# Second conditioning rows gathered in the load phase and placed before the first router; first group's values in another bank; expert read ahead of two transposes

**Profiler page.** How to read it: one execution, slowest core, us unless ns; L and a number is a source line. 1 busy time by engine, 2 the same in 40 slices (tenths; PEclk the granted TensorE clock), 3 DMA queues, 4 the chain that set the end, 5 groups by cost and what they waited for, 6 DMA issues and landing times.

```text
span 509.5 us, 7591 instructions
## 1 busy us (share of the span) xinstructions
PE 432.4 (85%) x2532; PEld 350.6 (69%) x2547; DVE 267.9 (53%) x632; ACT 193.3 (38%) x486; POOL 202.0 (40%) x221
## 2 busy tenths in 40 slices
PE   1689558999999999977799999998799999999800
PEld 0468547988989898976477777865477777777600
DVE  2787504657565575665433333569544444444447
ACT  3483410544344353325343333253344444444200
POOL 5422161112121112305355554014667777777500
PEclk9988675999999999989899999999899999999955
DMA  6860000000000000801998100110233333333266
GB/s 186 294 166 2 1 10 0 1 1 0 0 0 0 0 0 7 242 1 28 275 237 168 37 0 0 52 33 1 72 94 101 103 101 102 103 103 103 82 217 207
DMA packets 36841, 39.90 MB, mean 78 GB/s; under 512 B 5345, under 2 KB 31889, under 8 KB 36689
## 3 DMA queue, kind: packets, MB, share of 16 engines
q1 hardware_dynamic: 31649, 26.99, 19.4%
q0 software_dynamic: 5024, 12.59, 7.7%
q10 hardware_dynamic: 144, 0.00, 0.0%
HBM read 31.31 MB, written 8.26 MB: 78 GB/s over the span
## 4 chain that ended last, share of the span: by engine, by line
PE 73%; DVE 11%; DMA 5%; issue 4%; ACT 3%; POOL 3%; SPq 0%; DVEq 0%; POOLq 0%; ACTq 0%
PE qbanks L857 11%; PE bank L876 8%; PE bank L490 7%; PE bank L492 7%; PE bank L491 7%; PE bank L529 5%; PE qbanks L490 5%; PE qbanks L492 4%; PE qbanks L491 4%; DVE x L1827 3%; PE bank L520 2%; PE qbanks L847 2%; PE bank L866 2%; PE bank L546 1%; DMA wqkv<-in_L_ffn_wq 1%
## 5 line engine op out<-in xcount | busy, mean ns | idle before, releaser
L857 PE MATMUL qbanks<-w,xT 128*128 x188 | 64.9, 468 | 0.5 <-ACT xT L1188 0.5
L1386 POOL DMA_INDIRECT expert_rows<-yb,sidx x47 | 46.3, 986 | 21.1 <-DVE yb L1762 10.7
L1378 POOL DMA_INDIRECT xg<-feature_rows,gidx x47 | 45.9, 976 | 16.3 <-issue 11.9
L876 PE MATMUL bank<-w_s,aT 88*128 x188 | 49.5, 386 | 1.4 <-DVE aT L1766 1.4
L876 PEld LDWEIGHTS bank<-w_s,aT 88*128 88x128 f32 x188 | 36.0, 192 | 14.2 <-issue 1.9
L1772 DVE TENSOR_TENSOR prod<-h,qbanks 128x176 f32<-128x176 f32 x47 | 15.9, 338 | 54.4 <-ACT h L1196 54.4
L1314 POOL TENSOR_TENSOR qk<-qk,rot 128x512 f32<-128x512 f32 x16 | 20.4, 1275 | 59.4 <-DVE rot L1475 59.4
L857 PEld LDWEIGHTS qbanks<-w,xT 128*128 128x128 f32 x188 | 32.8, 195 | 11.0 <-issue 1.3
L490 PE MATMUL bank<-wo_h,oT_h 128*128 128x256 f32 x128 | 38.5, 301 | 0.7 <-DVE oT_l L1603 0.7
L492 PE MATMUL bank<-wo_h,oT_l 128*128 128x256 f32 x128 | 36.4, 284 | 0.0
L491 PE MATMUL bank<-wo_l,oT_h 128*128 128x256 f32 x128 | 36.3, 284 | 0.0
(11 more groups left out here) (236 smaller groups left out, 1088.6 us busy)
## 6 DMA issues: line engine op xcount, KB each, us to landing
w<-in_L_ffn_w_routed SPq DMA_DIRECT2D x4, 1408.0 KB
back<-expert_rows SPq DMA_DIRECT2D x8, 512.0 KB, 7.3
w_s<-in_L_ffn_w_routed SPq DMA_DIRECT2D x2, 1408.0 KB
wqkv<-in_L_ffn_wq SPq DMA_DIRECT2D x4, 512.0 KB, 6.7
wo_raw<-in_L_ffn_wo SPq DMA_DIRECT2D x4, 512.0 KB, 4.5
wa<-in_L_ffn_qnorm_w SPq DMA_DIRECT2D x1, 1024.0 KB, 9.7
wg_s<-in_L_ffn_wg SPq DMA_DIRECT2D x2, 512.0 KB, 5.5
wu_s<-in_L_ffn_wu SPq DMA_DIRECT2D x2, 512.0 KB, 6.7
```

The lines of the kernel that those rows point to most:

```text
L857: last = pe.matmul(qbanks[:, 2 + i % 2, 0:2 * HID], xT[i % 2][:, k, :], w13[:, k, bass.ds(e, 1), :].rearrange("p a n -> p (a n)"), start=k ...
L876: last = pe.matmul(down_bank[i % 2][:, 0:D], aT[i % 2][0:HC, k, :], w2_s[0:HC, k, bass.ds(e, 1), :].rearrange("p a n -> p (a n)"), start=k ...
L1378: nc.gpsimd.indirect_dma_start(xg[i % RING][:], None, feat[:, :], bass.IndirectOffsetOnAxis(ap=gidx[:, i:i + 1].bitcast(U32), axis=0),).th ...
L1386: nc.gpsimd.indirect_dma_start(yrows[:, :], bass.IndirectOffsetOnAxis(ap=sidx[:, i:i + 1].bitcast(U32), axis=0), yb[i % RING][:], None,).t ...
```

**Timings so far.**

- median of 3 runs: 508.94 us (508.25 to 512.93)
- profiled execution, its own time: 511.3 us
- span in the profile: 509.5 us
- busy share of the span: PE 85%, PEld 69%, DVE 53%, ACT 38%, POOL 40%
- mean granted TensorE clock: 0.93
- chain that ended last, by engine: PE 73%, DVE 11%, DMA 5%, issue 4%, ACT 3%, POOL 3%

**Reference program.**

```python
def cond(x, index, weights):                  # both layers
    return jnp.einsum('bct,bcd->bdt', x, weights[index])

def layer0(x):                                # rmsnorm, attention, mixture
    q, k, v = h @ wq, h @ wk, h @ wv          # h = rmsnorm(x)
    q, k = rope(rmsnorm(q)), rope(rmsnorm(k))
    o = softmax(causal(q k^T / sqrt(128))) v
    x1 = x + o @ wo
    return x1 + sum_e combine[:, e] * ((silu(t @ wg[e]) * (t @ wu[e])) @ wd[e])   # t = rmsnorm(x1), top 2 of 8

def layer1(x):
    return shared(x) + sum_over_top4 prob * (silu((x @ w1[e]) * (x @ w3[e])) @ w2[e])

x = x + layer0(cond(x, i0, cw0))
x = x + layer1(cond(x, i1, cw1))
```

**Patch.** Five edits. GpSimd issues the eight gathers of the second conditioning rows in the load phase, four before and four after the root for groups 1 to 7, instead of after step 1. VectorE places them after the last `features_low`, ahead of `router0`, instead of before the loop. The values of group 1 (step 1 is the only `mid` step without `wo`) go to `end_bank`, whose fourth bank is X3, where the value columns of the step stood, instead of the first query bank; so TensorE waits for the copy of the value columns (`s_vc`) instead of the first scaled queries (`s_qpost`). ScalarE and VectorE read that bank. TensorE reads the first block's expert number ahead of the first two block transposes of the last phase.

```diff
@@ TensorE, step
                     if q:
                         pe.wait_ge(s_hTl, t + 2)
-                        pe.wait_ge(s_qpost, 2 * t + 1)
+                        if wo:
+                            pe.wait_ge(s_qpost, 2 * t + 1)
+                        else:
+                            pe.wait_ge(s_vc, t + 1)
                     if end:
                         pe.wait_ge(s_x1, t - 1)
-                    values(1 - par, end_bank if end else o_bank)
+                    values(1 - par, end_bank if end or not wo else o_bank)
@@ TensorE, experts
+                pe.wait_ge(s_btab, 1)
+                e = {0: block_expert(0)}
                 block_T(0)
                 block_T(1)
-                pe.wait_ge(s_btab, 1)
-                e = {0: block_expert(0)}
@@ ScalarE and VectorE, step
-                        b = (end_bank if end else o_bank)[a]
+                        b = (end_bank if end or not wo else o_bank)[a]
@@ GpSimd
             nc.gpsimd.tensor_tensor(qk[:, H:QK, 0:2 * HALF], qk[:, H:QK, 0:2 * HALF], rot[:, H:QK, :],
                                     ALU.add).then_inc(s_krot, 1)
+            for t in range(4):
+                gather(1, t, s_crow1)
             pool.wait_ge(s_ms, 2)
             nc.gpsimd.tensor_tensor(rms[:, 1:T], rms[:, 1:T], mhalf[:, 1:T], ALU.pow).then_inc(s_rms, 1)
+            for t in range(4, T):
+                gather(1, t, s_crow1)
             step(0, 0, mid=False, k=False)
             step(1, 1)
-            for t in range(T):
-                gather(1, t, s_crow1)
@@ VectorE, before the loop
             step(1, 1, wo=False)
-            dve.wait_ge(s_zero1, 1)
-            dve.wait_ge(s_crow1, 16 * T)
-            place(1, wbd1, 0, T)
             with dve.Fori(1, T // 2) as i:
@@ VectorE, before the first router
             features_low(T - 1)
+            dve.wait_ge(s_zero1, 1)
+            dve.wait_ge(s_crow1, 16 * T)
+            place(1, wbd1, 0, T)
 
             router0()
```

**Predicted.** In the attention phase's first two steps TensorE waits for VectorE. Stall 8.5 + clock behind it 5.2 + values 2.8 + their clock 0.5 + expert read 0.5 - delayed root 0.5 = 17.0 us: 492 us, 487 to 497.

**Effect.** Change in run time: -3.7%.

| | before | after |
|---|---|---|
| median | 509.01 us (4 runs, 508.25 to 512.93) | 491.08 us (4 runs, 489.33 to 492.77) |
| ratio | | 0.9632, 95% interval 0.9572 to 0.9693 |
| profiled execution, its own time / span | 511.3 / 509.5 us | 491.74 / 489.9 us |
| mean granted TensorE clock | 0.93 | 0.96 |

The kernel is 17.9 us faster by the medians.

A forecast was written before the change was run, and what follows sets the result against it.

The forecast's parts named there:

- The stall: Step 2 of the attention phase: TensorE's 8.47 us of idle before the last head transposes goes, 8.5 us.
- The values' bank: Values of group 1 go into the value columns' bank about 2 us sooner; step 2 starts 2.8 us sooner.
- half a microsecond of clock: The 9 us behind the values, clock 0.50: if it stays up, 2 us more, counted as half a microsecond.
- The gathers' price: Load phase: eight gathers on GpSimd, some 10 us, may delay a root by up to 0.5 us.
- The expert read: Last phase: the read of the expert number overlaps a gather and saves perhaps 0.5 us.
- The strongest way to end slower: Gathers' 10 us delay the rows' root and first step, clock costs as much again: about 512 us; slower 0.02.

**Why the prediction was right.**

The prediction was 492 us with a range of 487 to 497 us; the kernel took 491.08 us. The main cause of the gain is that nobody waits any more for the second conditioning rows between steps 1 and 2. Before, GpSimd issued their eight gathers behind its rotations of group 1, VectorE stood 12.65 us for them, and TensorE stood 8.47 us for a head copy queued behind VectorE's wait. With the gathers alone issued in the load phase the kernel took 497.78 us against 510.06 us beside it, 12.3 of the 17.9 us. The mechanism is the one that was forecast. That the sum came within 1 us of the time is in part luck: two of its terms were off, in opposite directions, and are marked below.

In the kernel before, GpSimd's timeline has the last gather at 74.29 us. VectorE's has the placing of the gathered rows at 76.59 us, then the mean for the keys' norm and then the head copy; the copy is not the very next instruction, as the prediction has it, but the mean takes only 0.15 us.

```profile
74.29 0.94 POOL L1264 DMA_INDIRECT crows<-in_L_cond_weights,cidx  x1 [0.30 <-issue]
```

```profile
77.86 0.15 DVE L1516 TENSOR_SCALAR qkr<-qkss 128x1 f32<-128x1 f32 x1
77.93 0.68 DVE L1482 COPY qT<-bank 128x512 f32<-128x512 f32 x1
```

- **The stall, forecast 8.5 us.** Between the third and the last head transposes of step 2 the starts went from 9.07 to 0.43 us apart: 8.64 us.
- **The values' bank, forecast 2.8 us and half a microsecond of clock.** The values waited 1.77 instead of 3.79 us, VectorE's 2.85 us of idle in front of the low parts went, and from the transposes of step 1's probabilities to the first head transposes of step 2 9.46 us (50.77 to 60.23) became 6.57 us (51.71 to 58.28): 2.89 us. With this edit alone the stretch took the same 6.57 us, and the kernel 506.83 us against 510.06 us. The clock's half microsecond is another matter. From there to the third head transposes 9.36 us became 8.38 us in the changed kernel, 0.98 us at a granted clock of 0.80 instead of 0.69. With the bank alone that stretch took 9.31 us at 0.69, and with the gathers alone moved 9.16 us at 0.71. So the bank by itself did not raise the clock, for which the forecast counted the half microsecond; what raised it in the changed kernel stays open. The two stretches add up to 18.82 and 14.95 us, 3.87 us where 3.3 us were forecast.
- **The gathers' price, forecast up to 0.5 us for a delayed root.** This term was mis-sized: with the gathers alone moved, the root of the first queries (GpSimd's inverse square root for their norm) came 1.77 us later (34.98 instead of 33.21 us), over three times what was forecast, and VectorE idled 1.58 us for it. How much of it TensorE paid is open. Its transposes of step 1's probabilities came 0.53 us later than in the kernel before (51.30 against 50.77 us), and in both traces the clock had been low ahead of them (0.72 and 0.73 from 36 to 41 us). In three kernels whose code is that of the kernel before up to there, and whose clock was 1.00 up to there, they came at 48.20, 48.80 and 48.83 us, and against these they were 2.5 to 3.1 us late. The time lies between: with the gathers alone moved, the piece of work from step 1's to step 2's probabilities was 14.16 us shorter, but the kernel only 12.3 us faster. No run shows whether the late root lowers the clock there. In the changed kernel those transposes came at 51.71 us, 0.94 us later than in the kernel before, where the clock had been low at another place (0.50 from 26 to 31 us), so this figure isn't the gathers' alone.
- **The expert read, forecast 0.5 us.** The first block's products start 1.59 us behind the first block transposes (344.43 against 342.84 us in PE's timeline) instead of 2.16 us (363.19 against 361.03 us): 0.57 us. No run isolated it, and 0.1% is below what the times resolve.

By the traces the terms add up to 8.64 + 5.31 + 3.87 + 0.57 - 0.94 = 17.45 us, where 17.0 us were forecast, and the medians differ by 17.93 us. The 0.57 us too little for the values and their clock and the 0.44 us too little for the later start nearly cancel. The spans of the two profiled executions differ by 19.6 us; 1.57 us of the rest lie from 222.96 to 227.90 us in the kernel before, in work that the change doesn't touch: 4.94 us at a clock of 0.65 in that execution, 3.37 us at 1.00 in the changed kernel's.

The strongest way to end slower, gathers that hold back the first step for 10 us, did not come: in the kernel before, GpSimd stood idle for 5.28 and 4.79 us in that part of the load phase, and the eight gathers went there. But the mechanism is real. With only the placing moved and the gathers left behind step 1, GpSimd made the next root wait, VectorE idled 9.54 us for it, TensorE idled 3.94 us in front of the fourth scores, and the kernel was 7.0 us faster (503.02 against 510.06 us) instead of 12.3. The gathers had to move, not the waiting for them.

**What to carry to other kernels.**

A wait stops everything queued behind it on its engine (here 12.65 us of VectorE, and through one head copy 8.47 us of TensorE), so look at the instruction behind the wait and at who needs it, not at the transfer; and move the issue of a transfer as well as the wait, since the issues hold back what the issuing engine has queued behind them (here a root, for which VectorE idled 9.54 us). When an idle stretch of TensorE goes, count the low clock behind it as well: here 8.6 us of idle cost another 5.3 us. Compare traces over one piece of work between two marks, since the clock ahead of it can differ between executions of one kernel.

**What the runs showed of the hardware.**

VectorE's four copies of the placing, 32x256 each from and to SBUF, took 1.23 us where GpSimd ran nothing, 2.21 us where it ran a memset of 0.95 us (at 225.23 us after the change; the same with the placing alone moved), and 2.22 us where it ran a rotation of 1.28 us (at 64.54 us, with the gathers alone moved). One of the four copies took 1.25 to 1.28 us in these three traces, where each takes 0.28 to 0.29 us in the kernel before. With the rotation the DMA queues moved next to nothing, so the DMA traffic does not explain it. The Trainium skill, page "SBUF — State Buffer", section "Who interferes with whom", says that VectorE's copies can use a port pair which GpSimd shares, and that whichever is first then blocks the other for the whole instruction. The runs agree: a single copy of the four took the whole delay, and they grew by 0.98 us.

GpSimd's gathers grew too. A gather's issue took 0.94 us between steps 1 and 2 (the first 1.02 us), and 0.94 to 1.81 us in the load phase; in the changed kernel's timeline of POOL, four of the eight and the root between them:

```profile
23.30 1.81 POOL L1267 DMA_INDIRECT crows<-in_L_cond_weights,cidx  x1 [0.30 <-issue]
...
28.02 2.53 POOL L1328 TENSOR_TENSOR rms<-rms,mhalf 128x7 f32<-128x7 f32 x1
30.75 1.08 POOL L1267 DMA_INDIRECT crows<-in_L_cond_weights,cidx  x1 [0.19 <-issue]
32.13 1.37 POOL L1267 DMA_INDIRECT crows<-in_L_cond_weights,cidx  x1 [0.30 <-issue]
33.81 1.56 POOL L1267 DMA_INDIRECT crows<-in_L_cond_weights,cidx  x1 [0.31 <-issue]
```

VectorE had subtractions and table products with two inputs in SBUF beside them (32.00 to 34.55 us beside the last two), and the root in the same stretch took 2.53 instead of 1.50 us. That these cause it was not isolated by a run, and one row speaks against it: with the gathers alone moved, a gather at 25.16 us took 0.95 us with such a subtraction beside it from 25.28 us on, and the root took 1.54 us.
